# The gate of the graph layer as h/2 times (1 + tanh(h/2)), with the product on VectorE

## The diff under test

The SiLU of a chunk becomes two steps: ScalarE writes tanh of half the normed chunk into a tile of two buffers, and VectorE multiplies the chunk by (tanh + 1) in place. The factors 1/2 and the RMS weight move into the second layer's weights, which VectorE scales once at the start. ScalarE's layer norm of the next group goes ahead of the copy of the inverse norms; the tanhs of chunks 0 and 1 go ahead of ln2_out, those of 2 and 3 behind it. On VectorE the scaling of chunks 0 and 1 goes ahead of slots and gates (routing), and the products follow in two steps. TensorE takes the second layer's products of chunks 0 and 1 for both halves of the output first, then those of chunks 2 and 3.

```diff
+        half_tanh = sb("half_tanh", [128, 2, COLS])
+        half_rmsw = sb("half_rmsw", [128, GNN_CHUNKS])
...
-            act.activation(warm[:], minus_half[:, 0:1], ACT.Silu)
+            act.activation(warm[:], minus_half[:, 0:1], ACT.Tanh)
...
-            def silus(a):
-                for c in range(GNN_CHUNKS):
+            def tanhs(a, chunks):
+                for c in chunks:
                     act.wait_ge(S("scaled_done"), 4 * a + c + 1)
-                    act.activation(hid[:, c, :], hid[:, c, :], ACT.Silu, scale=rmsw[:, c:c + 1]
-                                   ).then_inc(S("silu_done"), 1)
+                    if c < 2:
+                        act.wait_ge(S("gated_done"), 4 * a)
+                    else:
+                        act.wait_ge(S("gated_done"), 4 * a + c - 1)
+                    act.activation(half_tanh[:, c % 2, :], hid[:, c, :], ACT.Tanh, scale=half_rmsw[:, c:c + 1]
+                                   ).then_inc(S("tanh_done"), 1)
+
+            def tanhs_1(a):
+                tanhs(a, range(2))
+
+            def tanhs_2(a):
+                tanhs(a, range(2, GNN_CHUNKS))
...
-                            ("D", numerators), ("B", v_out), ("A", rrms_out), ("Z", norm_1), ("C", x2_squares), ("B", ln2_out),
-                            ("A", silus)], once={1: other_weights})
+                            ("D", numerators), ("B", v_out), ("Z", norm_1), ("A", rrms_out), ("C", x2_squares), ("A", tanhs_1),
+                            ("B", ln2_out), ("A", tanhs_2)], once={1: other_weights})
...
+                for c in range(GNN_CHUNKS):
+                    dve.tensor_scalar(w2g[:, c, :], w2g[:, c, :], rmsw[:, c:c + 1], 0.5, ALU.mult, ALU.mult)
+                dve.tensor_scalar(half_rmsw[:], rmsw, 0.5, None, ALU.mult)
...
+            def gate(a, chunks):
+                for c in chunks:
+                    dve.wait_ge(S("tanh_done"), 4 * a + c + 1)
+                    dve.scalar_tensor_tensor(hid[:, c, :], half_tanh[:, c % 2, :], 1.0, hid[:, c, :], ALU.add, ALU.mult
+                                             ).then_inc(S("gated_done"), 1)
+
+            def gate_1(a):
+                gate(a, range(2))
+
+            def gate_2(a):
+                gate(a, range(2, GNN_CHUNKS))
...
-                            ("B", ropes_q), ("C", x2_out), ("D", slots), ("D", gates), ("A", scale_hid_1),
-                            ("B", maxes_1), ("A", scale_hid_2), ("B", maxes_2), ("A", x1_out)],
+                            ("B", ropes_q), ("C", x2_out), ("A", scale_hid_1), ("D", slots), ("D", gates),
+                            ("A", gate_1), ("B", maxes_1), ("A", scale_hid_2), ("A", gate_2), ("B", maxes_2),
+                            ("A", x1_out)],
...
-                pe.wait_ge(S("silu_done"), 4 * a + 4)
-                for n in range(PER_GROUP):
-                    for c in range(GNN_CHUNKS):
-                        last = pe.matmul(pa[n // 2][:, cols(n % 2)], hid[:, c, cols(n)], w2g[:, c, :],
-                                         start=False, stop=(n % 2 == 1 and c == GNN_CHUNKS - 1))
-                    if n % 2:
-                        last.then_inc(S("gnn_psum"), 1)
+                    pe.wait_ge(S("gated_done"), 4 * a + 2)
+                    gnn_terms(half, range(2))
+                for half in range(2):
+                    pe.wait_ge(S("gated_done"), 4 * a + 4)
+                    gnn_terms(half, range(2, GNN_CHUNKS)).then_inc(S("gnn_psum"), 1)
+
+            def gnn_terms(half, chunks):
+                for n in range(2):
+                    for c in chunks:
+                        last = pe.matmul(pa[half][:, cols(n)], hid[:, c, cols(2 * half + n)], w2g[:, c, :], start=False,
+                                         stop=(n == 1 and c == GNN_CHUNKS - 1))
+                return last
```

## The computation

```python
def _L0_gnn_ref(x, adjacency, epsilon, W1, b1, rms_weight, W2, b2):   # x is layer-normed
    neighbor_sum = jnp.einsum('bnm,bmd->bnd', adjacency, x)
    agg = epsilon * x + neighbor_sum
    h = jnp.einsum('bnd,dh->bnh', agg, W1) + b1          # 512 hidden features
    h = jax.nn.silu(_rmsnorm(h, rms_weight))
    return jnp.einsum('bnh,hd->bnd', h, W2) + b2
...
x = x + _L0_gnn_ref(_layernorm(x), adj, ...)
x = x + _L0_ffn_ref(_layernorm(x), ...)                   # attention, then the experts
```

## The kernel as it stood

| quantity | value |
|---|---|
| time, median of 3 | 1552.9 us (1552.75 to 1555.69) |
| profiled execution, its own time | 1553.15 us |
| span of the profiled execution | 1551.3 us |
| busy: TensorE, VectorE, ScalarE, GpSimd | 90%, 59%, 71%, 63% of the span |
| busy from 300 to 600 us: TensorE, VectorE, ScalarE, GpSimd | 269.22, 219.45, 226.55, 185.49 us |
| first and second part | about 0 to 950 us, 1000 to 1551 us |
| one turn of the pipeline in its steady state | 27.52 us (the table load ahead of the exponentials starts at 599.93 us and again at 627.45 us) |

### One profiled run, no edit

One profiled execution on the slowest core, in us unless ns is written; L12 is line 12 of the kernel. 1 busy time (PEld: TensorE's weight loads), 2 busy tenths in 40 slices (PEclk: granted clock), 3 DMA queues, 4 the chain that ended last, 5 costly groups with the idle time before them and its releaser, 6 DMA issues. The chain is left out here.

```text
span 1551.3 us, 46537 instructions
## 1 busy us (share of the span) xinstructions
PE 1403.7 (90%) x12744; PEld 1168.4 (75%) x12745; DVE 917.5 (59%) x3087; ACT 1099.2 (71%) x2993; POOL 970.2 (63%) x1020
## 2 busy tenths in 40 slices
PE   6999898898988989899898946999999999999997
PEld 4666666666666666666666635999999999999997
DVE  4677776777767777677676723444444444444443
ACT  2777868778687786877768634777777777777774
POOL 2266656566565665666666454777777767776776
PEclk9999999999999999999999956999999999999999
DMA  2711111111111111111111112444444544444443
GB/s 91 232 43 53 43 55 48 41 53 43 51 51 41 53 43 48 54 42 55 41 44 44 31 36 65 63 62 62 62 62 62 67 69 63 62 63 60 64 62 40
DMA packets 124757, 90.08 MB, mean 58 GB/s; under 512 B 17328, under 2 KB 111664, under 8 KB 124464
## 3 DMA queue, kind: packets, MB, share of 16 engines
q0 software_dynamic: 47360, 35.16, 16.4%
q1 hardware_dynamic: 76496, 53.29, 12.0%
q10 hardware_dynamic: 864, 1.19, 0.2%
HBM read 41.81 MB, written 47.78 MB: 58 GB/s over the span
## 5 line engine op out<-in xcount | busy, mean ns | idle before, releaser
L460 POOL DMA_INDIRECT out<-rope_q,token x272 | 420.3, 1545 | 173.0 <-issue 128.6
L609 ACT ACTIVATE hid<-w13e,attention_pack 128x768 f32 x272 | 254.4, 935 | 147.5 <-issue 135.8
L442 POOL DMA_INDIRECT sorted<-rows,slot x256 | 248.1, 969 | 170.0 <-DVE rows L857 99.5
L945 DVE TENSOR_TENSOR probsT<-pb,probsT 128x384 f32<-128x384 f32 x272 | 151.7, 558 | 286.1 <-ACT probsT L624 282.5
L1197 PE MATMUL pb<-tokT,hid 128*128 128x128 f32 x1632 | 231.4, 278 | 1.3 <-ACT tokT L616 1.2
L1202 PE MATMUL pb<-tokT,hid 128*128 128x128 f32 x1632 | 227.3, 276 | 0.0
L1197 PEld LDWEIGHTS pb<-tokT,hid 128*128 128x128 f32 x1632 | 205.1, 193 | 6.4 <-issue 2.3
L1202 PEld LDWEIGHTS pb<-tokT,hid 128*128 128x128 f32 x1632 | 204.9, 193 | 0.0
L524 ACT ACTIVATE probs<-pb,neg_max 128x128 f32<-128x128 f32 x512 | 182.4, 404 | 0.8 <-DVE neg_max L790 0.4
L1060 PE MATMUL pa<-gnn_pack,hid 128*128 128x128 f32 x1024 | 127.7, 285 | 35.2 <-ACT hid L505 35.2
L1060 PEld LDWEIGHTS pa<-gnn_pack,hid 128*128 128x128 f32 x1024 | 121.6, 198 | 41.3 <-ACT hid L505 41.3
(11 more groups left out here) (195 smaller groups left out, 2849.4 us busy)
## 6 DMA issues: line engine op xcount, KB each, us to landing
probs<-sorted SPq DMA_DIRECT2D x272, 66.0 KB, 2.0
xs<-in_x SPq DMA_DIRECT2D x32, 256.0 KB, 2.6
adj_in<-in_adj SPq DMA_DIRECT2D x32, 256.0 KB
out<-xs SPq DMA_DIRECT2D x32, 256.0 KB, 2.3
out<-rope_q,token POOLq DMA_INDIRECT x272, 3.3
sorted<-rows,slot POOLq DMA_INDIRECT x256, 2.3
w13e<-in_w13e SPq DMA_DIRECT2D x1, 3072.0 KB, 13.9
out<-zero_rows SPq DMA_DIRECT2D x1, 2048.0 KB, 22.7
```

Of the source, the lines that this page charges most:

```text
L442: pool.indirect_dma_start(t["sorted"][:], bass.IndirectOffsetOnAxis(ap=slot[:, n, k:k + 1], axis=0), rows[:, n, :], None).then_inc(scatter ...
L460: pool.indirect_dma_start(t["out"][:], bass.IndirectOffsetOnAxis(ap=token[:, u:u + 1], axis=0), expert_out[:, u, :], None, compute_op=ALU. ...
L609: act.activation(w13[:, u % 2, :], w13e[:, bass.ds(expert, 1), :].rearrange("p e n -> p (e n)"), ACT.Copy, scale=norm2[:, 0:1]).then_inc(S ...
L945: dve.tensor_tensor(hhT[:, u % 2, :], pb[2 + u % 2][:, 0:HID_WIDE], act_g[:, u % 2, :], ALU.mult).then_inc(S("hh_done"), 1)
```

## Measured

Change in run time: +3.9%.

The changed kernel takes 1615.38 us (median; 1610.78 to 1618.79), the kernel before 1553.58 us: a ratio of 1.0394, 95% interval 1.036 to 1.0428. It is 61.8 us slower. The profiled execution has a span of 1608.9 us.

A forecast was written before the change was run, and what follows sets the result against it. The first part was taken as a loop of waits bounded by VectorE's and GpSimd's lists, 27.15 us per turn instead of 27.52; 0.37 us over some 31 turns saves 11 to 12 us, giving 1541 us, range 1521 to 1557.

The forecast's parts named there:

- every instruction at its old duration: First part's turn: idle times and added work counted from the old profile; TensorE's work stays as it is, no clock term.
- The table loads go, and VectorE has room for the four products: ScalarE loses 2.56 us of loads per turn; VectorE's 4.0 us of idle time takes 2.9 us for four products, 0.6 us waits.
- VectorE's list: VectorE's work and waits in a first-part turn: 27.52 - 4.0 + 2.9 + 0.6 = 27.0 us.
- GpSimd's loop: Scatters wait for later gates, in the first part's turn: 27.52 - 2.21 - 0.51 + 2.5 = 27.3 us.
- 2.5 us of delay: Estimated delay per turn of GpSimd's scatters, as gates stand behind 1.41 us of scaling and the wait for it.
- 0.51 us of room: Gap between the second norm's rstd ending at 606.88 and its normalisation starting at 607.39, subtracted in full from the turn.
- A turn between the two loops: First part's turn put between 27.0 us (VectorE) and 27.3 us (GpSimd): 27.15 us, 0.37 us less than before.
- The strongest way to the other side: Products and delayed scatters stretch one loop by 0.9 us more: 28.05 us per turn, about 1569 us; slower had chance 0.20.

## Looking back

### Why the prediction was wrong

The forecast was 1541 us, 12 us faster; measured were 1615.4 us, 61.8 us slower. The main cause is the new place of the routing steps (slots and gates) on VectorE, behind the scaling of chunks 0 and 1: with these steps put back ahead of the scaling and all else of the change kept, the kernel took 1502.0 us, 113.4 us less. The late gates delay GpSimd's scatters, and with them the rstd behind them (the inverse deviation of the second norm); VectorE then waits for the rstd and TensorE for VectorE, and behind this stand TensorE's granted clock falls. The step of the forecast that failed is that it took every instruction at its old duration and put the fall of the clock at nothing.

- **The table loads go, and VectorE has room for the four products: right in kind, too small in size.** With slots and gates put back, the kernel took 51.5 us less than before, at 25.83 us per turn, although VectorE had all four products to do; the forecast had 27.0 us per turn by VectorE's list. That two loads of 1.28 us per turn go was an assumption, and the trace shows it: 2 of 63 loads are left. The Trainium skill, ScalarE: Activation LUTs, Table sets, lists tanh in the set of exp, and the trace agrees.
- **GpSimd's loop (gates, scatters, rstd, normalisation): seen, and undersized.** The forecast had the late gates delay the scatters, and came to 27.3 us per turn. At full clock the turn took 27.93 us in the changed kernel and 27.64 us with twelve transposes that nothing reads added on TensorE. From the rstd's start to the first scatter the kernel before took 621.25 - 605.84 = 15.41 us and the changed kernel, in a turn at full clock, 422.82 - 405.18 = 17.64 us: 2.23 us more, where the forecast had 2.5 us of delay less 0.51 us of room. The delay was about right, the room was not: of the 0.51 us between the rstd's end and the normalisation, 0.30 us is the way from one engine to the next. With VectorE waiting, the rstd ended at 614.68 + 1.05 = 615.73 us and the normalisation began at 616.03 us. The other mis-sized term is the scatters, taken at their old length: the first of a turn and the fourth, which begin while VectorE forms products, took 1.30 and 1.07 us where before they took 1.04 and 0.96 us.
- **A turn between the two loops, 27.15 us: a wrong step.** Of two loops the longer one sets the turn, so the forecast's own terms give 27.3 us. At full clock the late gates took back all that the rest had won: 1554.3 us with the transposes added against 1502.0 us with the routing steps put back, 52.4 us. This difference includes whatever the transposes themselves cost.
- **The step that decided the sign: every instruction was taken at its old duration.** The forecast counted waits and did not ask what a wait of VectorE does to TensorE. VectorE waits 1.5 us per turn for the rstd, TensorE stands 2.4 us before the transposes of hn (the second norm's output), and behind that stand its clock fell to half in most turns (mean 0.93 instead of 0.99; four transposes in 1.12 us instead of 0.66 us; one turn 31.10 us, its neighbour with the full clock 27.93 us). Twelve transposes that nothing reads, put into this stand, held the clock at 1.00 and took 61.0 us off, with the wait for the rstd as long as in the changed kernel: with these 1554.3 us the change comes out even with the 1553.5 us of before. In the changed kernel's own trace 20 of 31 turns have a clock below 1.00, and they took 52 us more than 20 turns of 27.93 us; most of the other 9 us is that a turn at full clock was shorter with the transposes, 27.64 us.
- **The strongest way to the other side** (the products or the delayed scatters stretch one of the two loops) had the right loop as one of its two, with 1569 us as its price, 46 us short of what was measured: the clock was not in it.

In sum, from the kernel before: -51.5 us for the change without the new place of the routing steps, +52.4 us for the late gates at full clock, +61.0 us for what the added transposes undid, most of it the clock; together +61.9 us. The three are differences between whole kernels, so they add up by themselves; what each run shows by its trace is that the wait, or the clock, is there or gone. That new place alone, in the kernel before, cost 7.5 us: the first scatter came 2.2 us later there too, but GpSimd had 2.2 us idle in the turn of 27.52 us, and TensorE's stand before the transposes of hn stayed at 0.5 us in most turns.

Left open: of the 51.5 us, how much is the table loads, how much ScalarE's order and the early products on TensorE. No run separated these.

### What to carry to other kernels

When work is made shorter in a loop of several engines, write down for every side chain (here gates, eight scatters, rstd, normalisation) how long it is, and check it against the new, shorter turn: the swap of routing steps and scaling cost 7.5 us in a turn of 27.5 us, and 113 us where the rest of the turn could take 25.8 us. Keep early what starts a long chain on another engine, even where the step behind it looks more urgent. And price a new stand of TensorE with the clock as well as with its own length; where one can't be avoided, work that nothing reads can be cheaper than waiting.

### What the runs showed of the hardware that was not expected

- Stands of the same length did not have the same effect: in the changed kernel, after 2.44 us before the transposes of hn (the second norm's output) the clock stayed at 1.00 through one turn, and after 2.43 us it fell in the next. With 1.47 us of added transposes and a stand of 1.14 us, from 300 to 800 us, the mean was 1.00. A shorter stand there was not enough to keep the clock up: with the rstd put ahead of the last two scatters the stand was 0.92 us, TensorE stood 1.99 us at a later step instead, and the mean from 300 to 600 us was 0.90.
- Scatters issued by GpSimd took longer beside VectorE's products of two tiles in SBUF: in the changed kernel 1.30 us for the one that began at 604.39 us while the products ran from 603.48 to 604.77 us, 0.96 us for most others. The Trainium skill, SBUF — State Buffer, Terms, says that VectorE and GpSimd share a pair of ports and that the loser waits for the whole instruction; the rows agree in direction, but no run took this apart.
